# A graph-attention stack on one core: the end of each group's products in bank order, and the epilogue steps placed by kind of group

## The chip, the cores and the metric

The kernel runs on one core of a Trainium2 chip. The metric is the device time of one launch in microseconds. Engines are named as in the profile: PE multiplies matrices, DVE is the vector engine, ACT the scalar engine, POOL the general engine, SP issues transfers.

## The reference

Four graph-attention layers over the same 4096 nodes, 64 features and one 0/1 adjacency. A layer is, in short:

```
Wh = x @ W
e  = leaky_relu((Wh @ a1)[:, None] + (Wh @ a2)[None, :], slope)
attention = softmax(where(adj > 0, e, -big), axis=1)
x  = layernorm(x + elu(attention @ Wh))
```

The slopes are 0.2, 0.01, 0.01 and 0.2; the third layer has neither W nor elu.

## The kernel before

**Splitting the softmax.** exp(leaky_relu(s+d)) is a product of a row and a column factor, with one pair of factors where s+d is positive and another where it is negative. So a layer needs two sums over the edges, of the positive and of the negative ones, each with 0/1-like fp8 weights. PE takes a 128x128 block of edges as stationary operand and `vals` (130 columns: value and its low part, 65 each) as moving one.

**Tiling.** A layer (first, then three later ones, layer 1 to 3 here) has WG = 4 groups of 1024 rows (8 blocks of 128). In a group, 32 column tiles go by in NC = 16 chunks of two. Per chunk of a later layer: ACT makes the `steps` tiles (L1147, 128x1024; DVE makes one of the two, L1448, where `act_tiles` says 1), DVE makes the positive edges (L1484) and the negative edges (L1495), and PE multiplies: 16 matmuls for the positive half, 16 for the negative (`products`, L1054). `FINISH`, `SETUP`, `COMBINE_AT` and `EVACUATE_AT` are the places, in chunks, at which each engine's hand-written stream takes up the other work of a group.

**Buffers.** `steps` has 4 slots, so ACT is at most 4 chunks ahead of DVE. Edges of a later layer have 8 half slots, so DVE is at most 4 chunks ahead of PE; a slot is free when PE has counted `edges_used` for its half, or, for chunk 15, when all three banks of that half are counted. The sums of a group lie in PSUM in three banks for the positive and three for the negative half, with blocks 0 to 2, 3 to 5 and 6 to 7.

**Epilogue of the group before**, done while the next group runs: ACT copies the positive banks (`evacuate`, L611), DVE adds the negative ones (`combine_sums`, L623, 3+3+2 instructions), then `quotient` (four DVE instructions, L633 to L642), `exponential` (ACT, L649), `residual` (DVE, L657 to L664), `centered_squares` (ACT, L670), `variance` (DVE, L676), `inverse_deviation` (POOL, L683) and `normalize` (DVE, L689), which completes x. The next group's chunk 0 may start in a positive bank when that bank is copied, in a negative one when it is added.

**Setup for the next layer**: PE transposes the finished x (L941), ACT copies it, PE projects (L948), ACT copies `proj`. In group 3 DVE also finds the next layer's shift and first values (L1350 to L1391), and ACT its factors (L1167) and splits (L1192); the rest of that is done in group 0 (the LATE names), where PE also sums the features (L1101). `empty_rows` (six small matmuls, L1068) comes after chunk 14 in group 0 and after chunk 8 in the others. In layer 3 the groups after the first have no setup. At the end comes the last group's epilogue by itself and the output.

Each engine's stream is straight-line code in a fixed order, so an instruction that waits holds all behind it on its engine.

## Time and profile before

| | |
|---|---|
| median of 3 runs | 709.79 us (709.79 to 712.28) |
| the profiled execution | 707.1 us |
| its span | 705.3 us |
| busy, PE / ACT / DVE | 599.9 / 596.0 / 581.6 us |
| granted PE clock, mean | 0.939 of full |
| chain that ended last, by engine | PE 35%, ACT 26%, DVE 21%, issue 8% |

The chain of waits is the sequence of work that ended last. Three engines are busy for 82 to 85% of the span each. A matmul of the products is shown with about 223 ns, but they are pipelined: 64 of them take 3.68 us from start to start, 0.0575 us each. In this text T is the start of chunk 14's first matmul in a group; from T to T of the next group is one period. 1.84 us is a chunk on PE.

### The profile page before, as it was taken

What the parts mean: (1) busy time and instruction counts of PE and PEld (TensorE: products, weight loads), DVE (VectorE), ACT (ScalarE), POOL (GpSimd) and SP (SyncE); (2) the same over time, 40 slices, a digit from 0 to 9 for tenths busy, and PEclk for the clock granted to TensorE, in tenths of its full rate; (3) what the DMA queues carried; (4) which work ended last, traced back from release to release, by engine and by line L of the source; (5) the groups of instructions that cost most, each with busy time, mean ns of one, the idle gap of its engine ahead of it and who ended that gap; (6) DMA issues with size and microseconds to landing.
All of it is one profiled execution on the core that took longest, in us unless ns stands there. A gap on an engine that the chain in (4) does not pass through costs nothing.

```text
span 705.3 us, 20747 instructions
## 1 busy us (share of the span) xinstructions
PE 599.9 (85%) x8992; PEld 576.3 (82%) x8992; DVE 581.6 (82%) x1150; ACT 596.0 (85%) x700; POOL 42.8 (6%) x22
## 2 busy tenths in 40 slices
PE   5689799799997799989896898989797797999990
PEld 5578789799996789979796788988797697999990
DVE  5899999998879689696878679797878777988963
ACT  3878977787889889798898879799899787989970
POOL 0000030020000101010000101000000100101000
PEclk9699999899999899999998899999999898999995
DMA  9999999997320010101010010101001010100000
GB/s 304 384 407 408 409 408 408 409 351 255 121 62 2 1 32 2 32 2 32 2 32 2 2 31 2 32 3 31 3 2 32 1 32 1 48 2 17 2 17 17
DMA packets 40974, 76.53 MB, mean 109 GB/s; under 512 B 23088, under 2 KB 23088, under 8 KB 40880
## 3 DMA queue, kind: packets, MB, share of 16 engines
q1 hardware_dynamic: 40560, 75.13, 29.6%
q8 instruction: 71, 1.16, 0.8%
q14 instruction: 23, 0.19, 0.2%
q10 hardware_dynamic: 320, 0.05, 0.0%
HBM read 74.07 MB, written 1.09 MB: 107 GB/s over the span
## 4 chain that ended last, share of the span: by engine, by line
PE 35%; ACT 26%; DVE 21%; issue 8%; DMA 5%; POOL 2%; another core or an unknown queue 0%; ACTq 0%; POOLq 0%; DVEq 0%; SPq 0%
PE ps L1054 28%; ACT steps L1147 21%; DVE mask L1311 6%; DMA mask<-in_adjT_dram 3%; DVE edges L1484 3%; POOL small L683 2%; DVE sums L623 2%; PE ps L948 2%; ACT sums L611 2%; DVE edges L1495 2%; PE ps L1068 2%; PE ps L1101 2%; PE ps L941 1%; DVE stage L1495 1%; DMA stage<-in_adjT_dram 1%
## 5 line engine op out<-in xcount | busy, mean ns | idle before, releaser
L1147 ACT ACTIVATE steps<-srow,cols 128x1024 fp8e4<-128x1024 f32 x488 | 519.5, 1143 | 5.0 <-DVE edges L1484 3.0
L1054 PE MATMUL ps<-vals,edges 128*128 128x130 f16 x5120 | 354.7, 223 | 51.4 <-DVE sums L623 20.8
L1054 PEld LDWEIGHTS ps<-vals,edges 128*128 128x128 fp8e4 x5120 | 324.8, 98 | 66.1 <-issue 24.0
L1054 PE MATMUL ps<-vals,stage 128*128 128x130 f16 x3072 | 193.8, 222 | 2.5 <-issue 2.5
L1054 PEld LDWEIGHTS ps<-vals,stage 128*128 128x128 fp8e4 x3072 | 186.6, 98 | 4.0 <-issue 3.1
L1484 DVE SCALAR_TENSOR_TENSOR edges<-steps,mask 128x512 uint32<-128x512 uint32 x160 | 110.1, 688 | 31.0 <-PE ps L1054 13.2
L1495 DVE TENSOR_TENSOR edges<-steps,mask 128x512 uint32<-128x512 uint32 x136 | 93.3, 686 | 4.6 <-PE ps L1054 4.6
L1484 DVE SCALAR_TENSOR_TENSOR stage<-steps,mask 128x512 uint32<-128x512 uint32 x96 | 66.2, 690 | 29.3 <-PE ps L1054 16.6
L683 POOL TENSOR_TENSOR small<-small,halfneg 128x8 f32<-128x8 f32 x16 | 42.1, 2633 | 653.3 <-DVE small L676 653.3
L1495 DVE TENSOR_TENSOR stage<-steps,mask 128x512 uint32<-128x512 uint32 x96 | 65.8, 685 | 1.9 <-PE ps L1054 1.9
L1311 DVE TENSOR_SCALAR mask<-mask 128x1024 uint8<-128x1024 int32 x82 | 55.4, 690 | 3.3 <-DMA mask<-in_adjT_dram 3.1
L611 ACT COPY sums<-ps 128x390 f32<-128x390 f32 (+1 forms) x48 | 18.5, 452 | 38.7 <-PE ps L1054 35.8
L1051 PE MATMUL ps<-vals,mask 128*128 128x130 f16 x384 | 49.2, 224 | 0.0
L623 DVE SCALAR_TENSOR_TENSOR sums<-ps,cols,sums 128x130 f32<-128x130 f32 x128 | 36.9, 346 | 14.2 <-ACT sums L611 5.3
L1051 PEld LDWEIGHTS ps<-vals,mask 128*128 128x128 fp8e4 x384 | 37.9, 99 | 0.0
L941 PE MATMUL ps<-ident,x 128*128 128x128 f32 x64 | 13.3, 349 | 25.7 <-DVE x L689 21.1
L1311 DVE TENSOR_SCALAR mask<-stage 128x1024 uint8<-128x1024 int32 x46 | 31.2, 689 | 2.3 <-DMA stage<-in_adjT_dram 2.2
L941 PEld LDWEIGHTS ps<-ident,x 128*128 128x128 f32 x64 | 8.9, 175 | 27.6 <-DVE x L689 22.5
L670 ACT ACTIVATE sums<-sums 128x512 f32<-128x512 f32 x16 | 10.2, 638 | 11.5 <-DVE sums L664 11.5
L1068 PE MATMUL ps<-hsum,tiny 1*128 1x195 f32 (+1 forms) x96 | 18.3, 321 | 0.0
L1448 DVE TENSOR_SCALAR steps<-srow,cols 128x1024 fp8e4<-128x1024 f32 x24 | 18.0, 748 | 0.0
L689 DVE SCALAR_TENSOR_TENSOR x<-sums,small 128x512 f32<-128x512 f32 x16 | 11.0, 689 | 8.0 <-POOL small L683 7.9
(91 smaller groups left out, 319.2 us busy)
## 6 DMA issues: line engine op xcount, KB each, us to landing
mask<-in_adjT_dram SPq DMA_DIRECT2D x82, 512.0 KB, 10.1
stage<-in_adjT_dram SPq DMA_DIRECT2D x46, 512.0 KB, 9.0
srow<-row_scratch SPq DMA_DIRECT2D x11, 512.0 KB, 4.9
x<-in_x_dram SPq DMA_DIRECT2D x4, 256.0 KB, 4.6
out_dram<-x SPq DMA_DIRECT2D x8, 128.0 KB, 2.5
row_scratch<-proj SPq DMA_DIRECT2D x11, 4.0 KB
wall<-in_W_dram SPq DMA_DIRECT2D x4, 16.0 KB, 8.5
srow<-in_a_dram SPq DMA_DIRECT2D x3, 0.5 KB, 6.5
```

The lines of the kernel that those rows point to most:

```text
L611: copy(m.sums[:, b:b + n, :].rearrange("p b n -> p (b n)"), m.ps[:, P_BANK + j, 0:n * 2 * F]).then_inc(e.positive_read, 1)
L623: nc.vector.scalar_tensor_tensor(m.sums[:, b, :], m.ps[:, N_BANK + j, n * 2 * F:(n + 1) * 2 * F], us[:, g * WB + b:g * WB + b + 1], m.sums ...
L683: nc.gpsimd.tensor_tensor(m.deviation, m.square_sum, m.halfneg[:], ALU.pow).then_inc(e.rstd_ready, 1)
L941: last = nc.tensor.transpose(m.ps[:, bank, n * P:(n + 1) * P], m.x[:, b:b + 2, :].rearrange("p b f -> p (b f)"), m.ident[:])
L1051: nc.tensor.matmul(sums, m.mask[:, g, t, half, n * P:(n + 1) * P], vals[:, t, part::2, :], start=False, stop=False, skip_group_check=True)
L1054: last = nc.tensor.matmul(sums, lhs, vals[:, t, part::2, :], start=t == 0 and b % 3 == 0, stop=t == NB - 1, skip_group_check=True)
L1068: nc.tensor.matmul(m.ps[:, P_BANK + j, 0:n * 2 * F].rearrange("p (n f) -> p n f", n=n)[:, :, 0:F], m.tiny[0:1, :].to_broadcast([1, P]), m. ...
L1147: last = nc.scalar.activation(m.steps[:, c % TRING, u, :], m.srow[:, g % 2, :], ACT.Relu, scale=-K, bias=d_column(g, last_layer)[:, t:t + ...
L1311: nc.vector.tensor_scalar(mask8[:, g, t, :, :].rearrange("p h n -> p (h n)"), stage_of(n), 0, EDGE_BYTE, ALU.is_gt, ALU.mult).then_inc(mas ...
L1448: last = nc.vector.tensor_scalar(m.steps[:, c % TRING, u, :], m.srow[:, g % 2, :], d_plain(g, last_layer)[:, t:t + 1], EDGE, ALU.is_lt, AL ...
L1484: nc.vector.scalar_tensor_tensor(edge_words(slot(g, c, 0, first)), steps32[:, tslot], EDGE_WORD, mask, ALU.bitwise_xor, ALU.bitwise_and).t ...
L1495: nc.vector.tensor_tensor(edge_words(slot(g, c, 1, first)), steps32[:, tslot], mask, ALU.bitwise_and).then_inc(edges_ready, 1)
```

## The change

In a later layer PE no longer multiplies chunks 14 and 15 one after the other. `last_products` waits for the edges of chunk 15 and then goes through both chunks bank by bank: positive bank 0, negative bank 0, positive bank 1 and so on. In the last group of the last layer that is done with chunks 12 to 15. The slots of a chunk in such a set (but chunk 15) are counted as used with their last block. The last epilogue is done in two parts (blocks 0 to 5, then 6 and 7). The places are now by kind of group: "first" (group 0), "last" (group 3 of a layer with a successor) and "middle" (all others, the last layer's group 3 too). The first layer keeps its own places, but its group 3 takes the moved ones of the next layer's shift and values. DVE makes one more tile of `steps` in four (the groups 0 and 3).

```diff
+TOGETHER = {True: (), False: (NC - 2, NC - 1), "last group": (NC - 4, NC - 3, NC - 2, NC - 1)}
-ACT_TILES_ENDS = (2, 2, 2, 2)
+ACT_TILES_ENDS = (2, 2, 1, 2)
-EVACUATE_AT = {True: 1, False: 2}
-COMBINE_AT = {True: (0, 0, 0), False: (1.5, 2, 2.5)}
-FINISH = {(True, False): (2, 6, 4, 8, 6, 8), (True, True): (1, 3, 2.5, 4, 4, 5),
-          (False, False): (3, 6, 5, 8, 7, 9), (False, True): (3, 5, 4.5, 6, 6, 7)}
-SETUP, SETUP_SOON = (7, 12, 9, 15), (5, 8, 6, 10)
+EVACUATE_AT = {(True, "middle"): (1, 1, 1), (True, "last"): (1, 1, 1),
+               (False, "first"): (1, 1, 1), (False, "middle"): (1, 1, 2), (False, "last"): (1, 1, 2)}
+COMBINE_AT = {(True, "middle"): (0, 0, 0), (True, "last"): (0, 0, 0),
+              (False, "first"): (0.5, 1, 1), (False, "middle"): (1, 1, 1.5), (False, "last"): (1, 1, 1.5)}
+FINISH = {(True, "middle"): (2, 6, 4, 8, 6, 8), (True, "last"): (1, 3, 2.5, 4, 4, 5),
+          (False, "first"): (1.5, 3, 2.5, 4, 4, 4), (False, "middle"): (2.5, 5, 4, 7, 6, 6), (False, "last"): (2, 4, 3.5, 5, 5, 5)}
+SETUP = {(True, "middle"): (8, 13, 10, 15), (True, "last"): (5, 8, 7, 10),
+         (False, "first"): (5, 7, 6, 9), (False, "middle"): (7, 11, 8, 15), (False, "last"): (5, 7, 6, 9)}
-HSUM_AT, SUM_AT, TINY_AT = 12, 14, (NC - 2, 8, 8, 8)
-DMAX_AT, DMAX_SPREAD_AT, SHIFT_AT, V_AT, VALUES_AT, SPLIT_AT, LOW_AT = 10, 8, 12, 13, 13, 15, 15
-LATE_SHIFT_AT, LATE_V_AT, LATE_VALUES_AT, LATE_SPLIT_AT, LATE_LOW_AT = 10, 12, 12, (13, 14), (13, 14)
+HSUM_AT, SUM_AT, TINY_AT = {True: 12, False: 11}, 14, (NC - 2, 8, 8, 8)
+DMAX_AT, DMAX_SPREAD_AT, SHIFT_AT, V_AT, VALUES_AT, SPLIT_AT, LOW_AT = 9, 7, 10, 11, 12, 14, 14
+LATE_SHIFT_AT, LATE_V_AT, LATE_VALUES_AT, LATE_SPLIT_AT, LATE_LOW_AT = 9, 10, 10, (12, 13), (12, 13)
...
+LAST_PARTS = (slice(0, 6), slice(6, WB))
...
+            def last_products(l, g, chunks):
+
+                here = HALVES[False]
+                for j, blocks in enumerate(BANK_BLOCKS):
+                    for part in range(2):
+                        if j == 0:
+                            pe.wait_ge(edges_ready, halves_before(l, False, 0) + g * len(here)
+                                       + here.index((NC - 1, part)) + 1)
+                        for b in blocks:
+                            n = b % 3
+                            sums = m.ps[:, (P_BANK, N_BANK)[part] + j, n * 2 * F:(n + 1) * 2 * F].rearrange(
+                                "p (n f) -> p n f", n=2)
+                            for c in chunks:
+                                for u in range(CT):
+                                    t = c * CT + u
+                                    lhs = edge_tiles(slot(g, c, part, False))[:, u, b * P:(b + 1) * P]
+                                    last = nc.tensor.matmul(sums, lhs, vals[:, t, part::2, :],
+                                                            start=False, stop=t == NB - 1, skip_group_check=True)
+                                if c < NC - 1 and b == WB - 1:
+                                    last.then_inc(edges_used, 1)
+                        last.then_inc((epi.positive_in_psum, epi.negative_in_psum)[part], 1)
...
+                        together = TOGETHER["last group" if last_layer and g == WG - 1 else first]
+                        if c not in together:
+                            for part in range(2):
+                                products(l, g, c, first, part)
+                        elif c == NC - 1:
+                            last_products(l, g, together)
...
+            evacuate(nc.scalar.copy, act, m, epi, L * WG - 1, (0, 1, 2))
+            for work in (exponential, centered_squares):
+                for part, blocks in enumerate(LAST_PARTS):
+                    work(nc, act, m, epi, L * WG - 1, blocks, part)
...
+            for part, blocks in enumerate(LAST_PARTS):
+                combine_sums(nc, dve, m, epi, k, WG - 1, us, ((0, 1), (2,))[part])
+                quotient(nc, dve, m, epi, k, x, blocks, part)
+            for part, blocks in enumerate(LAST_PARTS):
+                residual(nc, dve, m, epi, k, blocks, part)
+            variance(nc, dve, m, epi, k, len(LAST_PARTS))
```

The six places of `FINISH` are those of quotient, exponential, residual, squares, variance and normalize; a half means between the positive and the negative edges of the next chunk. The four of `SETUP` are transposes, copy of the transposed x, projection and copy of `proj`.

## Rows read from the trace of the kernel before

**Rows 1.** stages: length, busy us of PE, PEld, DVE, ACT, POOL; granted clock, DMA share
```profile
208.00:257.47 49.47, 39.09 (x544) 37.32 (x542) 39.70 (x85) 45.47 (x56) 2.62 (x1) 0.90 0.09 23
257.47:331.27 73.80, 68.14 (x1069) 66.18 (x1067) 63.35 (x116) 66.71 (x75) 5.23 (x2) 0.98 0.07 16
331.27:417.30 86.03, 73.47 (x1074) 70.73 (x1072) 66.89 (x140) 77.43 (x94) 4.25 (x2) 0.92 0.06 14
417.30:491.82 74.52, 68.35 (x1070) 66.22 (x1068) 63.35 (x116) 66.81 (x75) 5.23 (x2) 0.98 0.06 16
491.82:578.62 86.80, 72.27 (x1074) 69.57 (x1072) 67.06 (x140) 77.31 (x94) 4.25 (x2) 0.94 0.06 14
578.62:617.99 39.37, 34.95 (x527) 33.63 (x525) 32.52 (x59) 32.96 (x35) 2.62 (x1) 0.91 0.08 22
617.99:650.38 32.39, 30.98 (x521) 30.40 (x519) 28.94 (x53) 29.95 (x32) 2.62 (x1) 1.00 0.04 10
...
682.77:705.30 22.53, 4.42 (x69) 4.16 (x66) 8.95 (x22) 2.52 (x5) 1.64 (x1) 0.67 0.06 13
```

**Rows 2.** waits of PE in 208:705 (us, times, longest)
```profile
PE ps L941 <- DVE x L689: 20.0, 7, 4.8
PE ps L1054 <- DVE sums L623: 18.6, 25, 1.6
...
PE ps L1054 <- issue: 4.6, 4, 2.1
```

**Rows 3.** timeline of PE, 616:651 (last bracket: idle before)
```profile
617.99 3.84 PE L1054 MATMUL ps<-vals,stage 128*128 128x130 f16 x64
621.68 1.43 PE L1054 MATMUL ps<-vals,edges 128*128 128x130 f16 x22
...
625.02 2.24 PE L1054 MATMUL ps<-vals,edges 128*128 128x130 f16 x36 [0.82 <-DVE sums L623]
...
640.09 1.14 PE L1068 MATMUL ps<-hsum,tiny 1*128 1x195 f32 x6
```

**Rows 4.** timeline of ACT, 616:651
```profile
620.43 1.15 ACT L611 COPY sums<-ps 128x390 f32<-128x390 f32 x3 [3.25 <-PE ps L1054]
621.46 7.39 ACT L1147 ACTIVATE steps<-srow,cols 128x1024 fp8e4<-128x1024 f32 x7
```

**Rows 5.** timeline of DVE, 616:651
```profile
621.38 0.87 DVE L623 SCALAR_TENSOR_TENSOR sums<-ps,cols,sums 128x130 f32<-128x130 f32 x3 [1.57 <-ACT sums L611]
...
625.49 0.69 DVE L633 SCALAR_TENSOR_TENSOR sums<-sums 128x520 f32<-128x520 f32 x1
...
627.85 0.69 DVE L1484 SCALAR_TENSOR_TENSOR edges<-steps,mask 128x512 uint32<-128x512 uint32 x1
...
629.05 0.75 DVE L1448 TENSOR_SCALAR steps<-srow,cols 128x1024 fp8e4<-128x1024 f32 x1
...
630.92 0.69 DVE L657 SCALAR_TENSOR_TENSOR sums<-sums 128x512 f32<-128x512 f32 x1
...
632.97 0.69 DVE L1484 SCALAR_TENSOR_TENSOR stage<-steps,mask 128x512 uint32<-128x512 uint32 x1
```

**Rows 6.** timeline of POOL, 616:651
```profile
636.15 2.62 POOL L683 TENSOR_TENSOR small<-small,halfneg 128x8 f32<-128x8 f32 x1 [31.61 <-DVE small L676]
```

**Rows 7.** timeline of PE, 365:400, layer 1 to layer 2
```profile
375.44 1.16 PE L1054 MATMUL ps<-vals,edges 128*128 128x130 f16 x16 [4.08 <-ACT sums L611]
...
394.24 1.12 PE L941 MATMUL ps<-ident,x 128*128 128x128 f32 x4 [3.45 <-DVE x L689]
```

**Rows 8.** stage view of PE alone: length, busy (matmuls), granted clock
```profile
395.00:399.00 4.00, 4.00 (x36) 0.50 0.00 0
```

**Rows 9.** timeline of DVE, 365:373
```profile
368.55 0.69 DVE L1376 SCALAR_TENSOR_TENSOR vals<-vals,stage 128x520 f16<-128x520 f16 x1
369.35 0.77 DVE L1391 TENSOR_TENSOR stage<-proj,cols 128x260 f32<-128x260 f32 x2
```

**Rows 10.** timeline of DVE at the program's end, 690:699
```profile
696.90 0.69 DVE L689 SCALAR_TENSOR_TENSOR x<-sums,small 128x512 f32<-128x512 f32 x1 [1.75 <-POOL small L683]
```

More of the change, by code:

```diff
@@ L597, in fast_epilogue_semaphores, with evacuate @@
     return e
+LAST_PARTS = (slice(0, 6), slice(6, WB))
 def each(v):
-    return v.unsqueeze(2).to_broadcast([P, WB, D])
-def evacuate(copy, eng, m, e, k):
-    if k >= 1:
-        eng.wait_ge(e.x_ready, k)
-    for j, blocks in enumerate(BANK_BLOCKS):
+    return v.unsqueeze(2).to_broadcast([P, v.shape[1], D])
+def evacuate(copy, eng, m, e, k, banks):
+    for j in banks:
+        blocks = BANK_BLOCKS[j]
+        if k >= 1:
+            eng.wait_ge(e.x_ready, k)
         eng.wait_ge(e.positive_in_psum, k * 3 + j + 1)
@@ L667, in centered_squares, with quotient @@
-def centered_squares(nc, act, m, e, k):
-    act.wait_ge(e.center_ready, k + 1)
-    apart(act, k)
-    nc.scalar.activation(m.high[:, :, 0:D], m.low[:, :, 0:D], ACT.Square).then_inc(e.square_done, 1)
-def variance(nc, dve, m, e, k):
-    dve.wait_ge(e.square_done, k + 1)
+ALL = slice(0, WB)
+def quotient(nc, dve, m, e, k, x, blocks=ALL, part=0):
+    high, low, recip = m.high[:, blocks], m.low[:, blocks], m.recip[:, blocks]
+    dve.wait_ge(e.sums_read, k * WB + blocks.stop)
+    nc.vector.scalar_tensor_tensor(high, low, 1.0 / LOW, high, ALU.mult, ALU.add).then_inc(e.nd_ready, 1)
+    dve.wait_ge(e.nd_ready, k + part + 1)
+    nc.vector.reciprocal(recip, high[:, :, D]).then_inc(e.recip_ready, 1)
+    dve.wait_ge(e.recip_ready, k + part + 1)
+    nc.vector.tensor_tensor(low[:, :, 0:D], high[:, :, 0:D], each(recip), ALU.mult).then_inc(e.h_ready, 1)
+    dve.wait_ge(e.h_ready, k + part + 1)
+    nc.vector.scalar_tensor_tensor(high[:, :, 0:D], low[:, :, 0:D], m.pcur[:, 3:4], x[:, blocks], ALU.max, ALU.add
+                                   ).then_inc(e.lifted, 1)
@@ new lines, in exponential, with residual @@
+def exponential(nc, act, m, e, k, blocks=ALL, part=0):
+    low = m.low[:, blocks, 0:D]
+    act.wait_ge(e.lifted, k + part + 1)
+    nc.scalar.activation(low, low, ACT.Exp, bias=m.pcur[:, 4:5]).then_inc(e.exp_done, 1)
+def residual(nc, dve, m, e, k, blocks=ALL, part=0):
+    y, center, total = m.high[:, blocks, 0:D], m.low[:, blocks, 0:D], m.total[:, blocks]
+    dve.wait_ge(e.exp_done, k + part + 1)
+    nc.vector.scalar_tensor_tensor(y, center, 1.0, y, ALU.min, ALU.add).then_inc(e.y_step, 1)
+    dve.wait_ge(e.y_step, (k + part) * 2 + 1)
+    nc.vector.tensor_reduce(total, y, op=ALU.add, axis=AX_X).then_inc(e.y_step, 1)
+    dve.wait_ge(e.y_step, (k + part) * 2 + 2)
+    nc.vector.memset(m.high[:, blocks, D], D * EPS)
+    nc.vector.scalar_tensor_tensor(center, each(total), -1.0 / D, y, ALU.mult, ALU.add).then_inc(e.center_ready, 1)
@@ L675, in variance, with centered_squares @@
+def centered_squares(nc, act, m, e, k, blocks=ALL, part=0):
+    act.wait_ge(e.center_ready, k + part + 1)
+    nc.scalar.activation(m.high[:, blocks, 0:D], m.low[:, blocks, 0:D], ACT.Square).then_inc(e.square_done, 1)
+def variance(nc, dve, m, e, k, parts=1):
+    dve.wait_ge(e.square_done, k + parts)
     apart(dve, k)
@@ L869, in setup, with kind @@
         def setup(g, first, last_layer):
-            if g == 0:
-                return None if first else (WG - 1, *SETUP_SOON)
-            if last_layer:
-                return None
-            if first:
-                return g - 1, *(SETUP_FIRST_SOON if g == WG - 1 else SETUP_FIRST)
-            return g - 1, *(SETUP_SOON if g == WG - 1 else SETUP)
+            if first and g == 0 or last_layer and g > 0:
+                return None
+            return (g - 1) % WG, *SETUP[first, kind(g, last_layer)]
+        def kind(g, last_layer):
+            return "first" if g == 0 else "last" if g == WG - 1 and not last_layer else "middle"
         @block.sync
@@ L1082, in layer @@
                             apart(pe, l)
-                        for part in range(2):
-                            products(l, g, c, first, part)
+                        together = TOGETHER["last group" if last_layer and g == WG - 1 else first]
[4 more added lines that the diff above has]
+                            last_products(l, g, together)
                         if setup(g, first, last_layer):
@@ L1093, in layer @@
                             spread_next(g, SPREAD_AT.index(c))
-                        if g == 0 and c == HSUM_AT:
+                        if g == 0 and c == HSUM_AT[first]:
                             if first:
@@ L1232, in layer @@
                     early = g == WG - 1 and not last_layer
-                    soon = g == 0 or early
                     for c in range(NC):
```

54 lines of the change are left out of this document (9 added, 45 removed).

## The prediction

> **What bounds the kernel now.** I read the stages first [rows 1]. A group of the last layer holds 16 chunks of 1.84 us and the empty rows (shown with 1.14, 1.07 us to the next start) on PE [rows 3], 30.5 us, and takes 32.39 us, as does the next one; so PE idles there for 1.9 us a group and its clock is full. In layers 1 and 2 the two middle groups have 1.45 us more of transposes and projection and take 73.8 and 74.5 us together against 64 us of PE work; group 3 with the next group 0 take 86.0 and 86.8 us. Then the waits of PE [rows 2]: 20.0 us for the finished x (seven times, ahead of the transposes), 18.6 us for DVE's sums (25 times, at group starts), and 4.6 us put to "issue", PE standing in the midst of matmuls whose edges are ready. No engine bounds it throughout. What bounds it is the handover between groups: copy, add, epilogue, x.
>
> Take the start of a last-layer group, T = 617.99 [rows 3, 4, 5]. In the old order positive bank 0 is complete after 38 matmuls of chunks 14 and 15, 2.19 us, and ACT's copy starts at T+2.44, 0.25 later; negative bank 0 after 54, 3.1 us, and DVE's first sum starts at T+3.39, 0.3 later. PE waits twice, the second time 0.82 us, and the start of a group costs 1.75 us: the 64 matmuls of chunks 0 and 1 need 3.68 us after T+3.68, and chunk 2 starts at T+9.1, not at T+7.36. From there PE never waits in this group: DVE keeps a lead of one to two chunks through the whole epilogue, since it makes eight halves of edges while others work for it.
>
> **The banks (nine group starts).** In the new order bank 0 is complete after 12 and 24 matmuls, bank 1 after 36 and 48, bank 2 after 56 and 64. With the same 0.25 and 0.3: copy 0 at T+0.95, sums 0 at T+1.7 to 2.5 (0.262 each), sums 1 at T+3.05 to 3.85. ACT has the copies of banks 0 and 1 one chunk earlier and is idle there anyhow (3.25 us before its copy) [rows 4]; its copy of bank 2 follows one tile (1.04) and ends at T+4.15, when PE wants it at T+4.4. Negative bank 2 is added by T+5.0, wanted at T+5.3. So PE's 1.75 us go, and chunk 2 could start at T+7.36.
>
> **What DVE can deliver (middle groups).** Here the gain has a price. Chunk 14's slots are now freed after 54 and 62 matmuls and not after 16 and 32, so DVE, which has chunks 0 and 1 done, stands until T+1.7, sums, stands again, and makes the positive edges of chunk 2 from T+3.85. Its durations [rows 5]: a half of edges 0.60, a steps tile 0.66, quotient 627.85-625.49 = 2.36, residual 632.97-630.92 = 2.06, variance 0.60. Adding in the new order: chunk 2 with the last sums to T+5.6; positive 3 to 6.2; quotient to 8.55; negative 3 and chunk 4 to 10.35. The residual now stands before chunk 5 and waits for ACT's exponential, which is behind three chunks of steps, six tiles of 1.04 after T+4.2, and 0.65 long: T+11.1. Residual to 13.2, steps tile to 13.85, chunk 5 to 15.05, chunk 6 to 16.25, variance to 16.9. Then `normalize` is at the same place as `variance`: DVE stands for the whole POOL instruction, 2.62 us [rows 6], to 19.6, and normalizes to 20.25. Before, eight halves of other work lay between the two. Chunk 7's positive edges are there at T+20.95.
>
> PE wants chunk 5 at T+12.9 and gets it at 14.55 (an instruction ends 0.09 after its successor's start): 1.65 us. It wants chunk 7 at 18.25 and gets it at 20.95: 2.7 us. It ends chunk 7 at T+22.85. In the last layer before, the same point was T+20.2. So the period there is 22.85 + 6 x 1.84 + 1.07 = 34.95, against 32.39: **+2.6 us, twice**. ACT, busy for 29.95 us of the 32.39 [rows 1], does not bound it.
>
> In the middle groups of layers 1 and 2 PE waited at that very point for x, already until about T+23 (part of the 20.0 us). So the saved start and the new stalls cancel: 36.4 a period, and 1.07 more for those after group 0, 37.5. Two together 73.9: **+0.1 and -0.6**. The first last-layer group, 39.37, had a long interrupted start at clock 0.91; it comes to 1.07+34.95 = 36.0: **-3.4**.
>
> **Group 3 and the next group 0.** Start, epilogue and x by the same additions: quotient after chunk 2, variance and normalize at chunk 5; x is ready at about the old place (T+18), since POOL's wait and the steps tile (one in four now, 0.66 on DVE for 1.04 on ACT) eat the chunk that is saved. The shift and the values are placed one or two chunks earlier, but low part and values 3 now stand before chunk 15's edges, for which PE's whole set waits: 0.80 for the one, from 368.55 to 369.35, and 0.69 for the other two [rows 9]. So T of the set comes about 1.5 us later, at 369.0 in layer 1. Then the start of the next layer: PE ended at 371.2 and waited 4.08 us for ACT, whose copy stood behind chunk 2's steps [rows 7]. One chunk earlier, with four tiles fewer in the group, ACT is in time, and PE ends its set at 372.7 and goes on. But again DVE decides: sums to 374.8, low part and values 1.5, chunk 2, quotient, residual, two more chunks with another low part, variance, 2.62 of POOL, normalize to 389.5, chunk 5's edges 390.8. PE stands there for nearly 4 us, as it stood 3.45 us for x at 394.24; its transposes come at 392.7. The features' sum one chunk earlier takes away only DVE's wait. After the transposes 23.1 us went by to the next T, about 2.6 of them at the low clock; I take 22 again. The pair comes to 83.6 us: **-2.4 and -3.2**. For group 0 after the first layer ACT limits, and only the copy comes earlier: **-1.1** of 49.47.
>
> **The end.** In the last group chunk 12 waits for chunk 15's edges. By DVE's order, 17 halves and two tiles after T+20.25, they are there at T+31.95; the set of 128 takes 7.36, to T+39.3 (before, T+36.2). But banks 0 and 1 are complete 1.84 earlier. Sums and quotient of blocks 0 to 5 (a half-known size: I take three quarters of each instruction's length and 0.15 fixed) to T+40.65, the small part to 42.4, both residuals to 45.0, variance to 46.1, POOL 1.64, normalize to T+48.5. Before it was 697.6-650.38 = 47.2 [rows 10]: **+1.3**. What follows (7.7 us to the span's end at 705.3) stays.
>
> Sum: 5.2+0.1-0.6-3.4-2.4-3.2-1.1+1.3 = -4.1 us.
>
> **Two costs of unknown size.** First, the clock. After its wait of 3.45 us PE ran at 0.50 of its clock, the level of 1.2 GHz: 36 matmuls in 4.0 us [rows 7, 8] where 2.1 would do, 1.9 us lost. The last-layer groups with waits of up to 0.8 us stayed at 1.00 [rows 1]. The new waits, 1.65 and 2.7 us with two chunks between, lie between these. A fall costs about 1.8 us, and there are seven middle groups: 0 to 12.6 us; I take half, 6. The Trainium skill (TensorE: Matmul & The Clock Gate, HAM oscillation) says that a PE that waits between short bursts has its clock halved again and starts every burst slowly; by that rule all seven fall, and the sum would be 6 us higher than mine. That rule speaks against this change, and the rows of the last layer show no such wait. Second, the interruptions: PE stood 4.6 us in four places at group ends [rows 2]. My additions leave them out; they can all return (+4.6) or hide in the wait at chunk 5 (0). I take 2.3.
>
> -4.1+6+2.3 = +4.2 us on the profiled 707.1, +0.6%. The median of the runs shown is 2.7 higher than that execution; on it, 714.0.
>
> **The rivals.**
> (a) The stall moves but costs nothing more: same places, full clock, no interruptions: -4 to +3, so 706 to 713. For it: the clock stayed at 1.00 in the last layer. Against it: the new waits are longer.
> (b) Faster, the other side: DVE keeps its lead. The point that decides is whether chunk 7's edges are there by T+18.3, 2.7 us earlier than I add up. That needs ACT's exponential not to hold DVE (0.8) and POOL's instruction at 1.64, as in some groups, and not 2.62, and a start with less standing. Then the 1.75 us of a group start are won nine times, 16 us, and the two layer starts keep their full 4 us of copy wait: down to 690; with half of it, 701. For it: 18.6 us of waits for sums are the largest single wait that the order of banks touches. Against it: DVE's own additions, in which little is unknown.
> (c) Worse: the clock falls in all seven and in the two group 3 as well: 720 to 724.
> (d) The change does not do what it says: the sets wait for chunk 15 longer than the old order would, so banks are complete no earlier. Before, DVE was two chunks ahead at T, so only where values stand in front: that is in the sum. I give it nothing of its own.
>
> **Chances.** Forecast (slower, 713 to 720) 0.38; (a) 0.27, most of it within 0.5%; (b) 0.30; (c) 0.05. The bound of 0.5%, 3.5 us, is about what this measurement can tell from no change. Faster by more 0.31, same 0.28, slower 0.41. The likeliest case's own range is 711 to 720. The range for 8 in 10 takes in (a) and the nearer half of (b): 701 to 721.
>
> **What would show it.** Right: at group starts PE waits for sums far less than 18.6 us in all; PE waits for L1484 edges of chunks 5 and 7 in middle groups, together about 4 us; `normalize` idles 2.6 us for POOL in every later group; last-layer periods near 35 us; the granted clock under 1.00 in some of them. Wrong: periods of 31 to 32 us in the last layer, or DVE's edges ahead of PE at chunk 7. Most likely to be wrong: DVE's lead at T, the clock, and the layer start, where ACT, DVE and PE hand over within 1 us of each other.

## The result: faster, 701.72 us against 709.79

The changed kernel takes 701.72 us (median of 4 runs, 698.63 to 703.93); the kernel before, beside it, 709.79. The ratio is 0.9869, 95% interval 0.9843 to 0.9894. The forecast was 714.0 and slower: wrong in sign, and the time lies near the low end of the range of 701 to 721. In three later sessions the kernel before had medians of 707.31 to 707.55 us, and two kernels that differ from the changed one in its last group alone stood at 0.992 of it. So the gain is 0.7 to 1.3%.

The profiled execution took 702.15 us with a span of 700.4, against 707.1 and 705.3: 4.9 us of span. The stage view of the changed kernel, at the points that answer to [rows 1], with the same columns and GB/s at the end:

```profile
208.00:258.09 50.09, 40.46 (x591) 37.81 (x588) 43.55 (x94) 39.82 (x51) 1.64 (x1) 0.97 0.09 23
258.09:330.56 72.47, 66.46 (x1069) 64.53 (x1068) 62.91 (x114) 67.06 (x74) 3.28 (x2) 1.00 0.07 17
330.56:418.08 87.52, 73.03 (x1074) 69.03 (x1072) 71.67 (x151) 69.47 (x86) 3.28 (x2) 0.96 0.06 14
418.08:490.09 72.01, 65.84 (x1068) 64.50 (x1067) 62.89 (x114) 67.05 (x74) 3.28 (x2) 1.00 0.07 17
490.09:575.41 85.32, 71.53 (x1074) 67.19 (x1071) 71.50 (x149) 69.68 (x86) 3.28 (x2) 0.98 0.06 14
575.41:610.57 35.16, 32.06 (x527) 31.41 (x525) 31.61 (x57) 33.23 (x35) 1.64 (x1) 1.00 0.09 24
610.57:644.64 34.07, 30.98 (x522) 30.40 (x520) 30.12 (x55) 31.64 (x34) 1.64 (x1) 1.00 0.05 10
644.64:700.40 55.76, 35.58 (x587) 34.56 (x584) 37.47 (x80) 30.82 (x37) 3.27 (x2) 0.87 0.05 11
```

The first two lines answer to 49.47 and 73.80 us of before. The last runs from chunk 14 of the group before the last to the end, where before it was 54.92 (650.38 to 705.30). Stage by stage the change is +0.6, -1.3, +1.5, -2.5, -1.5, -4.2, +1.7 and +0.8, together -4.9 us. The middle groups of layers 1 and 2 gain, the two stages of the last layer before its end lose 1.7 once and gain 4.2 once, and the end of layer 1 loses. In all middle groups the granted clock is 1.00.

From the first of these points to the end both kernels give PE the same work, so its busy time can be compared (before, then after: length, busy, granted clock, DMA share, GB/s):

```profile
257.47:705.30 447.83, 383.57 (x5903) 0.94 0.06 15
```

```profile
258.09:700.40 442.31, 375.47 (x5902) 0.97 0.06 15
```

PE is busy 8.1 us less and idle 2.6 us more, for as many matmuls. In this accounting the gain isn't in the waits, whose sum grew, but in the time that PE spends at the lower of its two clock levels, 1.2 GHz.

The waits of PE, to be read beside [rows 2]:

```profile
PE ps L1057 <- DVE edges L1514: 22.0, 16, 2.8
PE ps L1057 <- DVE stage L1514: 12.1, 10, 1.6
...
PE ps L1057 <- issue: 9.1, 12, 2.0
PE ps L1057 <- DVE stage L1525: 5.1, 5, 1.2
PE ps L958 <- DVE stats L1380: 3.5, 2, 1.7
PE ps L944 <- DVE x L692: 2.9, 2, 1.6
...
PE ps L1057 <- ACT sums L618: 1.0, 2, 0.8
PE ps L1057 <- DVE sums L630: 0.8, 2, 0.4
```

L1514 makes the positive and L1525 the negative edges; `stage` and `edges` are two names of their slots. The sums, 18.6 us before, are down to 0.8, x from 20.0 to 2.9, and ACT's copies, for which PE waited 11.6 us in the trace of before, to 1.0. In their place stand DVE's edges, 39.8 us by L1514 and L1525 together (one row of 0.6 isn't shown; 2.1 more stand ahead of the sets, L1080) against 0.4, and interruptions of 9.1 us where there were 4.6. So the waits moved from the handover to the edges, as the forecast had it.

One middle group of the last layer, on PE, DVE and POOL (against [rows 3], [rows 5] and [rows 6]); T is 610.57:

```profile
610.57 3.84 PE L1080 MATMUL ps<-vals,stage 128*128 128x130 f16 x64
...
625.10 2.01 PE L1057 MATMUL ps<-vals,edges 128*128 128x130 f16 x32 [1.49 <-DVE edges L1514]
...
630.56 2.01 PE L1057 MATMUL ps<-vals,stage 128*128 128x130 f16 x32 [1.60 <-DVE stage L1514]
```

```profile
612.23 0.87 DVE L630 SCALAR_TENSOR_TENSOR sums<-ps,cols,sums 128x130 f32<-128x130 f32 x3
613.60 0.88 DVE L630 SCALAR_TENSOR_TENSOR sums<-ps,cols,sums 128x130 f32<-128x130 f32 x3 [0.50 <-PE ps L1080]
...
621.64 0.69 DVE L663 SCALAR_TENSOR_TENSOR sums<-sums 128x512 f32<-128x512 f32 x1
...
626.77 0.69 DVE L679 TENSOR_REDUCE small<-sums 128x8 f32<-128x520 f32 x1
629.21 0.69 DVE L692 SCALAR_TENSOR_TENSOR x<-sums,small 128x512 f32<-128x512 f32 x1 [1.75 <-POOL small L686]
```

```profile
627.54 1.64 POOL L686 TENSOR_TENSOR small<-small,halfneg 128x8 f32<-128x8 f32 x1 [32.43 <-DVE small L679]
```

PE waits twice, 1.49 us at chunk 5 and 1.60 at chunk 7, and normalize stands for POOL. But POOL takes 1.64 us and not the 2.62 of [rows 6].

### The profile page after: what moved, and what is told of

It is laid out like the page before. It is cut to its first block and busy times, and to the rows that moved or that the text cites. A ratio compares the mean times of both kernels' runs of the same rounds, so it can differ in the third digit from the quotient of the medians.

```text
span 700.4 us, 20787 instructions
## 1 busy us (share of the span) xinstructions
PE 591.9 (85%) x8992; PEld 565.7 (81%) x8992; DVE 595.1 (85%) x1182; ACT 574.2 (82%) x678; POOL 33.6 (5%) x22
## 5 line engine op out<-in xcount | busy, mean ns | idle before, releaser
L1176 ACT ACTIVATE steps<-srow,cols 128x1024 fp8e4<-128x1024 f32 x464 | 497.2, 1143 | 10.1 <-DVE stage L1525 5.1
L1057 PE MATMUL ps<-vals,edges 128*128 128x130 f16 x5056 | 350.7, 223 | 51.3 <-DVE edges L1514 36.1
L1057 PEld LDWEIGHTS ps<-vals,edges 128*128 128x128 fp8e4 x5056 | 320.7, 98 | 66.7 <-DVE edges L1514 32.0
L1057 PE MATMUL ps<-vals,stage 128*128 128x130 f16 x2304 | 141.8, 218 | 17.3 <-DVE stage L1514 12.1
L1057 PEld LDWEIGHTS ps<-vals,stage 128*128 128x128 fp8e4 x2304 | 134.2, 95 | 20.7 <-DVE stage L1514 14.3
L1514 DVE SCALAR_TENSOR_TENSOR edges<-steps,mask 128x512 uint32<-128x512 uint32 x160 | 109.8, 686 | 22.3 <-PE ps L1057 15.5
L1525 DVE TENSOR_TENSOR edges<-steps,mask 128x512 uint32<-128x512 uint32 x136 | 93.1, 685 | 3.3 <-PE ps L1057 3.3
L1514 DVE SCALAR_TENSOR_TENSOR stage<-steps,mask 128x512 uint32<-128x512 uint32 x96 | 66.0, 687 | 6.9 <-issue 4.2
L1525 DVE TENSOR_TENSOR stage<-steps,mask 128x512 uint32<-128x512 uint32 x96 | 65.8, 685 | 1.5 <-PE ps L1057 1.5
L686 POOL TENSOR_TENSOR small<-small,halfneg 128x8 f32<-128x8 f32 x16 | 32.9, 2059 | 657.0 <-DVE small L679 657.0
L618 ACT COPY sums<-ps 128x390 f32<-128x390 f32 (+1 forms) x48 | 20.6, 448 | 35.9 <-PE ps L1080 23.2
L1080 PE MATMUL ps<-vals,stage 128*128 128x130 f16 x768 | 48.6, 218 | 1.7 <-DVE stage L1514 1.7
L1080 PEld LDWEIGHTS ps<-vals,stage 128*128 128x128 fp8e4 x768 | 45.0, 95 | 2.5 <-DVE stage L1514 2.1
L1478 DVE TENSOR_SCALAR steps<-srow,cols 128x1024 fp8e4<-128x1024 f32 x48 | 35.9, 748 | 0.1
L692 DVE SCALAR_TENSOR_TENSOR x<-sums,small 128x512 f32<-128x512 f32 x16 | 11.1, 693 | 24.4 <-POOL small L686 24.3
L656 ACT ACTIVATE sums<-sums,pcur 128x512 f32<-128x512 f32 (+2 forms) x17 | 12.0, 707 | 13.6 <-DVE sums L649 13.5
L1239 ACT COPY sums<-ps 128x512 f32<-128x512 f32 x12 | 6.9, 574 | 19.0 <-PE ps L944 19.0
```

The lines of the kernel that those rows point to most:

```text
L618: copy(m.sums[:, b:b + n, :].rearrange("p b n -> p (b n)"), m.ps[:, P_BANK + j, 0:n * 2 * F]).then_inc(e.positive_read, 1)
L656: nc.scalar.activation(low, low, ACT.Exp, bias=m.pcur[:, 4:5]).then_inc(e.exp_done, 1)
L686: nc.gpsimd.tensor_tensor(m.deviation, m.square_sum, m.halfneg[:], ALU.pow).then_inc(e.rstd_ready, 1)
L1057: last = nc.tensor.matmul(sums, lhs, vals[:, t, part::2, :], start=t == 0 and b % 3 == 0, stop=t == NB - 1, skip_group_check=True)
L1080: last = nc.tensor.matmul(sums, lhs, vals[:, t, part::2, :], start=False, stop=t == NB - 1, skip_group_check=True)
L1176: last = nc.scalar.activation(m.steps[:, c % TRING, u, :], m.srow[:, g % 2, :], ACT.Relu, scale=-K, bias=d_column(g, last_layer)[:, t:t + ...
```

## The experiments

**The kernel before against itself**, for what the measurement can tell.

> The kernel before, once more: ratio 1.000 within 0.3%. Its profiled execution of the first trace took 707.1 us where its timed runs took 709.8 and more. If the difference between executions is of the granted clock, this trace shows other falls of it than the seven after 208 us of the first trace; if it is of the interruptions of PE (put to issue), their sum differs from 4.6 us.

Measured: 705.57 us, ratio 0.9974 (0.9958 to 0.9990). An interval can miss the true ratio of 1 by 0.001, so I take 0.3% as what these sessions separate. In this trace PE's clock falls eight times between 208 us and its last product, in the first trace nine times (the expectation says seven, wrongly), partly at other places; the interruptions are 3.8 us in three places against 4.6. The two profiled executions took 706.8 and 707.1 us, so neither question is settled.

**No sets**: the changed kernel with the old order of banks.

```diff
-TOGETHER = {True: (), False: (NC - 2, NC - 1), "last group": (NC - 4, NC - 3, NC - 2, NC - 1)}
+TOGETHER = {True: (), False: (), "last group": ()}
```

> The changed kernel with its places, but PE takes the last chunks one after the other as before (no sets). Theory: the order of banks is what makes the early places pay. Without it negative bank 0 is complete 1.7 us later, DVE stands that much longer ahead of its first sum at nine group starts, and the time is 1.2 to 1.9% above the changed kernel, 1.000 to 1.006 of before; in the last layer the middle period goes from 34.1 to 35.0 us or more. Rival: the gain is in the places and the tiles moved from ACT to DVE; then this kernel is at 0.985 to 0.990, as the changed one.

Measured: 708.61 us, ratio 1.0010 (0.9988 to 1.0033): the new places alone win nothing. Its profiled execution took 715.98 us, 7 us over the median, so no length is read from its trace, the period of the last layer neither.

**The sets only**: the changed kernel with all the old places and the old share of tiles.

```diff
-ACT_TILES_ENDS = (2, 2, 1, 2)
+ACT_TILES_ENDS = (2, 2, 2, 2)
...
-               (False, "first"): (1, 1, 1), (False, "middle"): (1, 1, 2), (False, "last"): (1, 1, 2)}
+               (False, "first"): (2, 2, 2), (False, "middle"): (2, 2, 2), (False, "last"): (2, 2, 2)}
...
-              (False, "first"): (0.5, 1, 1), (False, "middle"): (1, 1, 1.5), (False, "last"): (1, 1, 1.5)}
+              (False, "first"): (1.5, 2, 2.5), (False, "middle"): (1.5, 2, 2.5), (False, "last"): (1.5, 2, 2.5)}
...
-          (False, "first"): (1.5, 3, 2.5, 4, 4, 4), (False, "middle"): (2.5, 5, 4, 7, 6, 6), (False, "last"): (2, 4, 3.5, 5, 5, 5)}
+          (False, "first"): (3, 5, 4.5, 6, 6, 7), (False, "middle"): (3, 6, 5, 8, 7, 9), (False, "last"): (3, 5, 4.5, 6, 6, 7)}
```

with SETUP, HSUM_AT and the shift and value places as before too. The pairs of lines are, in order, the tiles, EVACUATE_AT, COMBINE_AT and FINISH. The last epilogue in two parts stays.

> The changed kernel with all places and the tiles of ACT as before, so only the sets in bank order and the last epilogue in two parts are left. Theory (sets and places need each other): copies at chunk 2 come too late to use the earlier banks, and chunk 2's slots come free later; 0.995 to 1.003 of before. Rival (sets alone give the gain): 0.985 to 0.990. In the last layer a period of 32 to 32.5 us would say that the sets cost nothing there.

Measured: 710.17 us, ratio 1.0037 (1.0015 to 1.0058). PE's waits in it:

```profile
PE ps L1057 <- DVE sums L630: 17.5, 34, 0.8
PE ps L944 <- DVE x L692: 17.0, 9, 3.5
PE ps L1057 <- ACT sums L618: 11.1, 4, 3.9
```

They are close to those of the kernel before (18.6, 20.0 and 11.6): the early banks are of no use to a copy that comes at its old place. The last-layer periods are 32.69 and 32.89 us, a little over the old 32.39. Up to chunk 14 of the group before the last this kernel is level with the old one (650.24 against 650.38 us); what it loses, it loses in the last group, whose set of four waits for chunk 15's edges and then runs at the low clock:

```profile
683.13 0.61 PE L1080 MATMUL ps<-vals,edges 128*128 128x130 f16 x4 [3.72 <-DVE stage L1514]
```

From 650.24 to the end it takes 60.4 us, where the kernel before took 54.9. So in these traces the sets of two at the old places cost and bring nothing, and the set of four there costs about 5 us; in the changed kernel it waits 0.4 us. Neither half of the change gains alone; together they do: the changed kernel's median is 6.9 us under the one and 8.5 under the other.

**Normalize one chunk later**, at chunks 5, 7 and 6 of a first, middle and last group, so that DVE has work while POOL computes.

```diff
-(False, "first"): (1.5, 3, 2.5, 4, 4, 4), (False, "middle"): (2.5, 5, 4, 7, 6, 6), (False, "last"): (2, 4, 3.5, 5, 5, 5)
+(False, "first"): (1.5, 3, 2.5, 4, 4, 5), (False, "middle"): (2.5, 5, 4, 7, 6, 7), (False, "last"): (2, 4, 3.5, 5, 5, 6)
```

> The changed kernel with normalize one chunk after variance (first 5, middle 7, last 6). Theory: DVE's standing for POOL is pure loss; with it filled by the two halves of a chunk, PE's 1.6 us wait at chunk 7 shrinks by 1.2 us, in about 12 groups: 0.970 to 0.978 of before. Rival: POOL's instruction took 2.62 us before and 1.64 after because DVE works beside it in the one and stands in the other; here it takes 2.62 again, x is 1 us later, and less than half of that gain is left: 0.980 to 0.990.

Measured: 689.76 us, ratio 0.9770 (0.9741 to 0.9799), 12.0 us under the changed kernel by the medians and 7 by the ratios. A last-layer middle group of it, on POOL, DVE and PE:

```profile
647.05 2.62 POOL L686 TENSOR_TENSOR small<-small,halfneg 128x8 f32<-128x8 f32 x1 [30.58 <-DVE small L679]
```

```profile
646.89 0.68 DVE L1514 SCALAR_TENSOR_TENSOR stage<-steps,mask 128x512 uint32<-128x512 uint32 x1
...
649.70 0.69 DVE L692 SCALAR_TENSOR_TENSOR x<-sums,small 128x512 f32<-128x512 f32 x1 [1.53 <-POOL small L686]
```

```profile
644.62 2.01 PE L1057 MATMUL ps<-vals,edges 128*128 128x130 f16 x32 [1.48 <-DVE edges L1514]
...
651.05 2.01 PE L1057 MATMUL ps<-vals,edges 128*128 128x130 f16 x32 [0.74 <-DVE edges L1514]
```

POOL is back at 2.62 us, with DVE working beside it (in group 0, 3.28 us), and yet PE's wait for chunk 7 is gone: 1.48 us remain at chunk 5 and 0.74 at chunk 8, and the period falls from 34.07 to 33.20 us (619.80 to 653.00). The rival was right about POOL's length and wrong about its price. The stall that the forecast saw behind normalize was real and was the dear part of the change. In the profiled executions the span is 15.4 us shorter; from the first point of the stage view to the end (255.49 to 685.00) PE is busy 373.60 us, 1.9 less, and idle 10.9 us less, so most of the gain is in the waits.

**Normalize directly behind the variance in the kernel before**, to see POOL's length there.

```diff
-(False, False): (3, 6, 5, 8, 7, 9), (False, True): (3, 5, 4.5, 6, 6, 7)}
+(False, False): (3, 6, 5, 8, 7, 7), (False, True): (3, 5, 4.5, 6, 6, 6)}
```

> The kernel before with one edit: normalize stands directly behind variance (7 and 6), as it does in the changed one. Theory: POOL's instruction falls from 2.62 to 1.64 us, since DVE stands beside it, but DVE's standing takes 1.7 us of its lead in 12 groups; where PE waited for x it gains about 1 us by the earlier x, in the last layer it loses. Time 0.995 to 1.010 of before. Rival: standing costs nothing as long as x comes earlier; 0.985 or less.

Measured: 705.16 us, ratio 0.9956 (0.9930 to 0.9981), near what separates: the standing that costs 7 to 12 us in the changed kernel costs nothing clear in the old one. There, as its theory had it, PE's wait for x falls, from 20.0 to 12.3 us, but that for ACT's copies grows from 11.6 to 18.1. Its POOL and DVE in layer 2's first group, where the kernel before had POOL at 2.62 us and the variance 3.42 us ahead of normalize (390.08 and 393.50):

```profile
391.63 1.64 POOL L683 TENSOR_TENSOR small<-small,halfneg 128x8 f32<-128x8 f32 x1 [41.58 <-DVE small L676]
```

```profile
390.87 0.69 DVE L676 TENSOR_REDUCE small<-sums 128x8 f32<-128x520 f32 x1
393.31 0.69 DVE L689 SCALAR_TENSOR_TENSOR x<-sums,small 128x512 f32<-128x512 f32 x1 [1.75 <-POOL small L683]
```

With DVE standing, POOL takes 1.64 us in all thirteen places from the end of layer 0 on. In the old kernel as in the new, then, POOL takes 1.64 us wherever DVE stands. What lengthens it is not told as simply. In the kernel before, two group 3s have edges beside it and still 1.64 us; there POOL began 0.35 us ahead of the edges, where in the cases of 2.62 us the edges had begun first:

```profile
347.61 1.64 POOL L683 TENSOR_TENSOR small<-small,halfneg 128x8 f32<-128x8 f32 x1 [31.04 <-DVE small L676]
```

```profile
347.96 0.69 DVE L1484 SCALAR_TENSOR_TENSOR stage<-steps,mask 128x512 uint32<-128x512 uint32 x1 [0.43 <-PE ps L1054]
```

**A second power on POOL**, whole and then half as wide, in each of the twelve normalizations after the first layer; the result is not used. It makes DVE stand longer ahead of each normalize; what follows on PE is not only the wait at chunk 7.

```diff
+    if not isinstance(k, int) or k >= WG:
+        spare = m.stats[:, 20:28]          # half: [:, 20:24], and columns 0:4 of both inputs
+        nc.gpsimd.tensor_tensor(spare, m.square_sum, m.halfneg[:], ALU.pow)
     nc.gpsimd.tensor_tensor(m.deviation, m.square_sum, m.halfneg[:], ALU.pow).then_inc(e.rstd_ready, 1)
```

> The changed kernel with one more POOL instruction (the same power, into a spare tile) ahead of the real one in every normalization after the first layer, so DVE and with it PE wait 1.64 us longer at chunk 7. Theory of the forecast (a wait of about 3 us makes the granted clock fall in about half of the groups or more): 12 x 1.64 = 20 us and 1.8 us for each of at least four falls, 27 us or more, and the clock under 1.00 in the last layer's middle groups. Rival (the clock bears such waits between chunks): close to 20 us, 1.015 of before, clock 1.00 there.

> The changed kernel with a second, half as wide power (128x4) on GpSimd in each of the twelve normalizations after the first layer; its result is not used. It puts the wait of PE ahead of chunk 7 between the 1.60 us of the changed kernel, with which the clock stayed full, and the 3.20 us of the kernel with a whole second power, with which it fell in every middle group. Theory A, the step of my prediction with its own sizes (a wait near the forecast 2.7 us costs about half of the falls): if the half power takes 0.8 to 1.0 us, last-layer periods of 34.9 to 35.1 us where the clock holds and of 36.6 to 36.8 where it falls, 712 to 716 us at about half of them, or 718 to 721 us with all. Theory B: the clock holds at any wait under 3 us, and only the added GpSimd time counts: 701.7 + 12 x 0.9 = 712.5 us at most, 710 to 713, periods of 35.0, and a granted clock of 1.00 in every middle group.

Measured: the whole one 733.01 us, ratio 1.0386 (1.0335 to 1.0438); the half one 719.56 us, ratio 1.0182 (1.0148 to 1.0217). The whole one makes PE's wait at chunk 7 3.20 us in all seven middle groups, the half one 2.57 or 2.58 in six of them and 1.67 in the last layer's first; in the changed kernel it is 1.60 in six and 1.12 in that one. PE in the half one, chunks 5 and 7 of layer 2's first middle group, and below it the stage view of PE alone behind the wait for chunk 7, in its seven middle groups (length; busy; granted clock; DMA share, GB/s):

```profile
436.22 2.01 PE L1060 MATMUL ps<-vals,edges 128*128 128x130 f16 x32 [1.48 <-DVE edges L1517]
...
442.65 3.38 PE L1060 MATMUL ps<-vals,stage 128*128 128x130 f16 x32 [2.57 <-DVE stage L1517]
```

```profile
278.00:282.00 4.00, 3.13 (x32) 0.64 0.02 4
316.00:320.00 4.00, 2.56 (x41) 1.00 0.00 0
442.00:446.00 4.00, 3.35 (x33) 0.62 0.02 4
480.00:484.00 4.00, 3.31 (x32) 0.57 0.02 4
605.00:609.00 4.00, 2.41 (x42) 1.00 0.01 2
...
```

The clock falls in three of the six groups with the long wait, and 32 matmuls then take 3.4 to 3.5 us and not 2.0. The groups in which it fell and those in which it didn't have the same 2.57 or 2.58 us, so the length of the wait alone doesn't decide. The same view of the whole one:

```profile
280.00:284.00 4.00, 2.95 (x28) 0.60 0.02 4
...
488.00:492.00 4.00, 1.62 (x29) 1.00 0.00 0
...
```

Six of seven (the expectation of the half one says every group, wrongly). In the changed kernel, none of seven, nor in the seven each of the three variants below that keep its places (tiles, set of two, one part), with waits of 0.6 to 1.8 us. These counts are of one execution each, and the half one's was the fastest of its four: 714.74 us at a mean clock of 0.964, where the others took 718.7 to 721.3 us at 0.946 to 0.952. They may have had more falls; no trace shows it.

A plain sum of added waits and falls doesn't hold well. It gives 701.7 + 12 x 0.98 + 3 x 1.5 = 718.0 us for the half one, 3.2 more than the profiled 714.74, and 701.7 + 12 x 1.60 + 6 x 1.5 = 729.9 for the whole, 3.4 less than the profiled 733.25. From the first point of the stage view to the end (258.38 to 731.50) PE is busy 391.30 us in the whole one, 15.8 more than in the changed kernel, and idle 15.0 more: from 208 us to the last product its clock falls 14 times and not 4, so at other places than the middle groups too. Theory B of the half one, the clock holding under 3 us, falls. Its last-layer periods are 35.04 us with the clock at 1.00.

**The old share of tiles at the ends of a layer.**

```diff
-ACT_TILES_ENDS = (2, 2, 1, 2)
+ACT_TILES_ENDS = (2, 2, 2, 2)
```

> The changed kernel with 32 tiles of steps on ACT in the groups 0 and 3 as before, and none there on DVE. Theory: at the layer starts DVE decides now, not ACT; four tiles less on DVE are 2.6 us less there, four more on ACT 4.2 us; 0.985 to 0.995 of before, near the changed one. Rival: the tile shift is a main part of the gain; 1.000 or more.

Measured: 703.38 us, ratio 0.9953 (0.9926 to 0.9981). It is 1.7 us over the changed kernel, within what separates: no verdict.

**The last group**: a set of two there as elsewhere, and the last epilogue in one part.

```diff
-"last group": (NC - 4, NC - 3, NC - 2, NC - 1)}
+"last group": (NC - 2, NC - 1)}
```

```diff
-LAST_PARTS = (slice(0, 6), slice(6, WB))
+LAST_PARTS = (slice(0, WB),)
```

> The changed kernel with only the last two chunks together in the program's last group, as in all others, instead of the last four. PE then need not wait for chunk 15's edges before chunk 12: the wait there was 0.4 us. Banks 0 and 1 would be complete after 24 and 48 of 64 matmuls, 1.84 and 0.92 us before the end, instead of after 48 and 96 of 128 (3.7 and 1.8 us). DVE adds the first sums 2.51 us after its last edges in the changed kernel. Theory A (the set of four pays, since the sums and quotient of the first six blocks then lie beside the last matmuls): slower than the changed kernel by 0.3 to 1.5 us, 702 to 703. Theory B (nothing but the wait of 0.4 us counts): faster by up to 0.4 us, not to be told from it.

> The changed kernel with the last epilogue in one part as before, the set of four kept. The epilogue in two parts took from 682.30 to 689.67 us on DVE in the changed kernel. In one part DVE starts its quotient after the last sums, about 684.2, and needs 2.36 for the quotient, an exponential and 2.06 for the residual, the squares and 0.6 of variance, about 6.9 us in all, so variance ends at 691.1 to 691.5. Theory A (the parts hide work behind the last matmuls): 1.2 to 1.8 us slower than the changed kernel, about 703.2. Theory B (two parts cost in fixed lengths of instructions what they win): within 0.3 us of the changed kernel.

Measured: 702.35 us, ratio 0.9925 (0.9897 to 0.9952), and 701.68 us, ratio 0.9924 (0.9891 to 0.9957): no difference that the times can tell. The traces can. From the start of DVE's last edges to that of its last normalize it is 15.99 us in the changed kernel (675.44 to 691.43), 16.34 with the set of two (677.91 to 694.25) and 16.98 in one part (674.53 to 691.51). So the set of four is worth 0.35 us there and the parts 0.99, a little under the 1.2 to 1.8 that I expected.

**The residual half a chunk later too**, on top of the later normalize: in the middle groups, then in all.

```diff
-(False, "middle"): (2.5, 5, 4, 7, 6, 7)
+(False, "middle"): (2.5, 5, 4.5, 7, 6, 7)
```

```diff
-(False, "first"): (1.5, 3, 2.5, 4, 4, 5) ... (False, "last"): (2, 4, 3.5, 5, 5, 6)
+(False, "first"): (1.5, 3, 3, 4, 4, 5) ... (False, "last"): (2, 4, 4, 5, 5, 6)
```

> The kernel with normalize one chunk later, and in middle groups the residual between chunk 5's positive and negative edges and no more ahead of both. Theory: what PE waits for at chunk 5 (1.5 us in the trace of the changed kernel) is DVE's 2.06 us of residual ahead of the edges; half of it goes, in 7 groups: 0.6 to 1.0% below the kernel with normalize later. Rival: x comes later by the same and PE waits for it instead; no more than 0.2% below it.

> The fastest kernel so far (normalize one chunk later, the residual of the middle groups behind chunk 5's positive edges, 686.9 us) with the residual half a chunk later in group 0 and in the last group of a layer too. Theory A: as in the middle groups the half of edges then lies where DVE waits for ACT's exponential, 0.4 to 0.6 us in each of six groups: 683.5 to 686 us. Theory B: in these groups PE waits for the finished x and the next layer's values, the residual there is on the path, and half a chunk of edges more ahead of it delays x by 0.6 us each: 688 to 691 us.

Measured: 686.87 us, ratio 0.9713 (0.9684 to 0.9742), the fastest of all, 0.4 to 0.6% below the kernel with only normalize later, at the low edge of the 0.6 to 1.0% that I expected or under it, and with intervals that touch; and 689.08 us, ratio 0.9759 (0.9723 to 0.9796). PE in a middle group of the first, and POOL in the same group:

```profile
614.44 1.09 PE L1057 MATMUL ps<-vals,edges 128*128 128x130 f16 x16 [1.05 <-DVE edges L1525]
```

```profile
616.27 2.02 POOL L686 TENSOR_TENSOR small<-small,halfneg 128x8 f32<-128x8 f32 x1 [30.58 <-DVE small L679]
```

The wait at chunk 5 is 1.05 us where it was 1.48, and the period 32.60 (589.02 to 621.62). POOL takes 2.02 us here and 2.62 with normalize later alone, though in both two instructions for edges run beside it, the first begun 0.16 us ahead of POOL, and DVE then stands; why they differ is open. In the groups at a layer's ends the same step seems to cost: the second kernel's waits for x are 8.5 us against 6.0, as its theory B had it, but the two intervals overlap, so that isn't shown.

## Why the prediction was wrong

**The sum and its error.** I forecast +4.2 us on the profiled execution; it was -4.9. Of these 9.1 us, 6.0 are the clock's term, and 2.6 are a slip of my addition. "+2.6 us, twice" counts the middle period from 617.99 and the one from 650.38; but the end's term, T+48.5 against 47.2, starts at 650.38 and holds the second period already. Counted once, my additions give -6.7 and not -4.1, the forecast for the profiled execution is +1.6, and I would have said no change. The remaining 0.5 us is many misses that cancel. Of the other 3.1 of the 12.3 us between 714.0 and 701.7, 2.7 come of setting the sum on a median that far above the profiled execution: that execution was an ordinary one, as the later medians of 707.3 to 707.6 show.

**The failed step: the clock's term, and POOL's 2.62 us under it.** "A fall costs about 1.8 us, and there are seven middle groups: 0 to 12.6 us; I take half, 6." No middle group fell, so the term measured 0. A half would have been near for the wait that I computed: at 2.58 us three of six fell in the one execution traced, at 1.4 to 1.5 us each and not 1.8. The wait was 1.60 because POOL took 1.64. And the clock's whole effect had the other sign: PE's busy time fell by 8.1 us. The rows of before held both lengths, and I took the one of the same stage [rows 6] and not the one of the same situation: in [rows 10] normalize stands behind POOL with nothing between, as it does everywhere after the change, and waits 1.75 us. The Trainium skill (SBUF — State Buffer, Who interferes with whom) says that a DVE instruction with two inputs in SBUF contends with a GpSimd instruction that reads SBUF; edges are such an instruction. The runs agree in part: 1.64 us with DVE standing, and 2.02 to 3.28 beside edges that had begun before it, but 1.64 beside edges that began after it. I had not weighed it. The Trainium skill's other rule, that of the prediction (TensorE: Matmul & The Clock Gate, HAM oscillation), says that a PE that waits between short bursts is halved again, from which I took all seven; the case that the page tells of has longer waits than mine, so it didn't say that. At 1.60 us the clock fell in no group, at 3.20 in six of seven.

A smaller misreading stands beside it: between the variance and normalize the kernel before had four halves of edges (635.99 to 639.05), not eight.

**Point by point**, measured against the step of the prediction:

| step | forecast | measured |
|---|---|---|
| sums of banks 0 and 1 | T+1.7, T+3.05 | T+1.66, T+3.03 |
| PE's waits for sums | far under 18.6 us | 0.8 |
| residual starts, held by ACT's exponential | T+11.1 | T+11.07, not held |
| first edges of chunk 5 | T+13.85 | T+13.79 |
| variance, normalize | T+16.3, 19.6 | T+16.20, 18.64 |
| wait at chunk 5, chunk 7 | 1.65, 2.7 | 1.49, 1.60 |
| last-layer middle period | 34.95 | 34.07 |
| first last-layer group | 36.0 | 35.16 |
| middle groups of layers 1 and 2 | 73.9, 73.9 | 72.47, 72.01 |
| group 3 and next group 0 | 83.6, 83.6 | 87.52, 85.32 |
| first layer to layer 1 | 48.4 | 50.09 |
| set of four starts, last x ends | T+31.95, T+48.5 | T+30.94, T+47.48 |
| the clock's term | +6 us | 0 in the middle groups; 1.00 in all |
| interruptions | +2.3 | 9.1 us against 4.6, share on the path open |

The bank order was right to a few hundredths, and what DVE can deliver to 0.1 us up to the variance. On the way there two things differ that cancel: DVE stands 0.54 us ahead of chunk 3's edges (616.87) and the quotient comes 0.7 us later than forecast, while ACT's exponential is done 0.1 us before the residual wants it, so that it starts on its forecast place all the same. That is luck. With half a POOL step more put in, the kernel has the forecast period, 35.04 against 34.95. The time that POOL gave back, about 1 us, stands in all the middle groups: 0.7 to 1.0 us each under the forecast, in layers 1 and 2 and in the last group too.

**Group 3 with the next group 0** was the worst term: 3.9 and 1.7 us too low. ACT and PE in layer 1's:

```profile
335.85 0.48 ACT L618 COPY sums<-ps 128x390 f32<-128x390 f32 x1 [3.87 <-remote]
```

```profile
335.81 0.33 PE L1057 MATMUL ps<-vals,edges 128*128 128x130 f16 x3 [1.24 <-issue]
...
351.08 0.66 PE L944 MATMUL ps<-ident,x 128*128 128x128 f32 x4 [1.25 <-DVE x L692]
...
358.22 0.29 PE L958 MATMUL ps<-ident,stats 128*128 128x128 f32 x1 [1.73 <-DVE stats L1380]
...
371.61 3.85 PE L1080 MATMUL ps<-vals,stage 128*128 128x130 f16 x64 [0.86 <-DVE stage L1514]
...
392.68 3.62 PE L1057 MATMUL ps<-vals,edges 128*128 128x130 f16 x32 [2.83 <-DVE edges L1514]
```

At the group's start ACT's copy of positive bank 1 comes at 335.85, after 3.87 us that the trace puts to none of the engines ("remote"), and PE's interruption of 1.24 us ends at 335.81. The two go on together; what held them is open. DVE's sums wait 3.3 us for that copy, and x is late: the transposes come 20.5 us after T and not at about the old 18.75. Then PE waits 1.73 us for the shift's statistics, ahead of which nothing waited before: the shift was moved one chunk earlier on PE, and DVE isn't there. I put the shift's move at nothing. The set starts 41.05 us after T where I had 37.7, so 3.3 of the 3.9 us lie ahead of it. The set waits 0.86 us for chunk 15's edges, foreseen. The wait at chunk 5 of group 0 is 2.83 us, forecast as nearly 4, but PE also waits 1.23 and 1.08 us just ahead of it. The clock falls there, 32 matmuls in 3.62 us.

**The rivals.** (a), same places and full clock, is nearest to what happened in the middle groups, though it wanted no interruptions and there were 9.1 us; as written, -4 to +3, it misses -4.9, and without the slip it would have read about -6.6 to +0.4. (b) was not it, though its time was near and two of its three conditions came true (the exponential didn't hold DVE, POOL took 1.64 us): its point of decision was chunk 7's positive edges at T+18.3, and they came at T+19.9. (c) needs the waits of the doubled power. (d) had nothing in the changed kernel, where the banks are complete early; with the old places the set of four did wait 3.72 us. That the clock's other falls, those of before at the layer's joints, are fewer now (nine low stretches between 208 us and the last product before, four after) I had counted only in part, in the -3.4 of the first last-layer group. PE's busy time has it at 8.1 us, more than the whole gain; but how often the clock falls changes between executions of one kernel too, and no run changes the clock alone, so how much of the gain it is, as a cause, isn't shown.

**What stays open**: how much of the interruptions is on the path, and what they are; no run removes them alone. And what the new share of tiles at a layer's ends brings.

## What to carry to other kernels

Where a stage's order changes, take an instruction's length from the row whose neighbours are those of the new order, and ask what else on a shared port runs beside it. Where sums run from point to point, check that each period belongs to one term. And when an engine must wait for another's short instruction, put its own work in between even if that makes the other slower: here POOL lost 1 us each time and the kernel gained 7 to 12. That is shown where PE waits for DVE's edges: in the kernel before, where PE waited at that point for x, the same standing cost nothing clear.

## What the runs showed of the hardware

POOL's power of 128x8 took 1.64 us with DVE standing. Beside edges that had begun before it, it took 2.62 (normalize one chunk later), 3.28 in group 0s there, where a steps tile came first, and 2.01 or 2.02 in the middle groups of the fastest kernel; beside edges that began 0.35 us after it, 1.64. DVE's edges beside it kept their 0.69. A power of 128x4 took 1.01 us. After two waits of PE with about two chunks of work between them, the granted clock fell to the lower level (1.2 GHz) in none of seven middle groups of the changed kernel, where the second wait was 1.60 us (once 1.12), in three of six where it was 2.58 and in six of seven where it was 3.20, in one execution each. A fall cost 1.4 to 1.5 us in those three: 32 matmuls in 3.4 to 3.5 us and not 2.0.
